# x in two contiguous loads, and neighbouring chunks of adj in loads of 2 MB

## The chip, the cores and the metric

One core of a Trainium2 chip (trn2) runs the kernel. The metric is the device time of one launch in microseconds; before, the median of three runs was 926.6 us (926.42 to 927.37).

## The reference

N is 8192 and D is 64; everything is float32. adj is symmetric in its pattern only, not in its values.

```python
x   = layernorm(x + (adj @ x) @ weight)             # [8192, 64]
a   = adj + eye(N)
deg = a.sum(axis=1)
dinv = where(deg > 0, deg ** -0.5, 0)
x   = layernorm(x + ((dinv[:, None] * a * dinv[None, :]) @ x) @ W)
```

## The kernel before

adj (256 MB) is cut into 8 row blocks of 1024 rows, each of 32 chunks of 256 columns; a chunk is 1 MB, 128 partitions with 8 KB each. SBUF holds 17 chunks in slots; x transposed (2 MB) lies in the last two slots until its products are taken. SyncE issues all loads in the order of first use, and each waits until the matmuls that last read its slot are done (the semaphore chunk_used, counted in steps of the plan). The plan mixes uses of a chunk for layer 1, uses for layer 2 where the features of that block are ready, and batches of two chunks ("direct" and "sums") that serve both layers with fewer products, for which VectorE adds the quadrants in place. A block of adj whose rows' second layer can't be taken yet is loaded again later: 340 loads in all for 256 chunks. TensorE begins with the products of x (L414) and then runs the products with adj (L423) to the end.

Of the kernel before, what the change touches and what calls it, by code (L numbers as in the profile page):

```python
# [44 lines left out]
P = 128  # L45
EPS = 1e-5
TINY = 1.1754944e-38
CHUNK_TILES = 2
BATCH = 2
SLOTS = 17  # L50
X_SLOTS = 2
# [2 lines left out]
FIRST_FILL = 7  # L54
SECOND_FILL = 1
LAST_FILL = 5
X_LOADS = 4
COLS = 512
BLOCK = 2 * COLS
GROUP = 2  # L60
# [118 lines left out]
def chunks_of(step):  # L179

    if step[0] == "use":
        return [(step[3], step[4])]
    return [(step[1], step[2] * BATCH + u) for u in range(BATCH)]
# [8 lines left out]
def place_loads(streams, per_block):  # L192


    def name(step, chunk):
        b, c = chunk
        return b, c, step[0] == "use" and step[1] == 2 and c // per_block >= b + 2

    uses = {}
    for n, step in enumerate(streams):  # L200
        for chunk in chunks_of(step):
            uses.setdefault(name(step, chunk), []).append(n)
    free = [(0 if s < SLOTS - X_SLOTS else 1, s) for s in range(SLOTS)]
    loads, load_of, current, count = [], [], {}, [0] * SLOTS
    for n, step in enumerate(streams):
        load_of.append([])
        for chunk in chunks_of(step):
            key = name(step, chunk)
            if uses[key][0] == n:
                free.sort()  # L210

                near = [abs(s - loads[load][2]) < 16 for _, s in free for load in load_of[n][-1:]]
                after, s = free.pop(near.index(True) if near else 0)
                assert after <= n
                count[s] += 1
                current[key] = len(loads)
                loads.append((*chunk, s, count[s], after))
                free.append((uses[key][-1] + 1, s))
            load_of[n].append(current[key])
    return loads, load_of  # L220


def place_banks(plan):


    parts, ends, latest, emptied = [], 0, {}, {}
    for step in plan:
        if step[0] == "use":
            bank = step[2]
            parts.append([bank not in latest, False, emptied.pop(bank, 0)])  # L230
            latest[bank] = parts[-1]
        elif step[0] in ("direct", "sums"):
            parts.append(None)
        elif step[0] == "end":
            ends += 1
            latest.pop(step[2])[1] = True
            emptied[step[2]] = ends
    return parts


def two_layers(nc, adj_chunks, xT_halves, params, out):
    n_chunks = adj_chunks.shape[0]
    D = out.shape[3]
    N = 2 * xT_halves.shape[1]
    BLOCKS = N // BLOCK
    TILES = N // P
    BT = BLOCK // P
    HT = BT // 2
    CHUNKS = TILES // CHUNK_TILES
# [2 lines left out]

    plan = make_plan(BLOCKS, CHUNKS // BLOCKS)
    streams = [step for step in plan if step[0] in ("use", "direct", "sums")]
    loads, load_of = place_loads(streams, CHUNKS // BLOCKS)
    parts = place_banks(plan)
    turns = [step[1:] for step in plan if step[0] == "turn"]

    ones_turned = [n + 1 for n, (layer, _, _) in enumerate(turns) if layer == 1]
    batches = [step[1:] for step in streams if step[0] == "direct"]  # L260

    direct_done = [n + 1 for n, step in enumerate(streams) if step[0] == "direct"]
    batch_done = [n + 1 for n, step in enumerate(streams) if step[0] == "sums"]

    with ExitStack() as ctx:
        def sb(name, shape):
            return ctx.enter_context(nc.sbuf_tensor(name, shape, F32))
# [4 lines left out]
        def sem(name):  # L272
            return ctx.enter_context(nc.semaphore(name))


        slots = sb("slots", [P, SLOTS, CHUNK_TILES, BLOCK])

        xT = slots[:, SLOTS - X_SLOTS:SLOTS].rearrange("p s k i -> p (s k i)")
# [46 lines left out]
        weights_loaded = sem("weights_loaded")  # L325
        x_loaded = [sem(f"x_loaded{i}") for i in range(X_LOADS)]
        slot_loaded = [sem(f"slot_loaded{s}") for s in range(SLOTS)]
# [46 lines left out]
        @block.sync  # L374
        def _(sp):
            sp.dma_start(params_sb, params).then_inc(weights_loaded, 16)
            for i in range(X_LOADS):
                part = slice(i * N // 2 // X_LOADS, (i + 1) * N // 2 // X_LOADS)
                sp.dma_start(xT[:, part], xT_halves[:, part]).then_inc(x_loaded[i], 16)
            waited = 0  # L380
            for b, c, s, _, after in loads:
                if after > waited:
                    sp.wait_ge(chunk_used, after)
                    waited = after
                sp.dma_start(slots[:, s], adj_chunks[b * CHUNKS + c]).then_inc(slot_loaded[s], 16)

        @block.tensor
        def _(pe):
# [18 lines left out]
            for q in range(GROUPS):  # L407
                if q % (GROUPS // X_LOADS) == 0:
                    pe.wait_ge(x_loaded[q // (GROUPS // X_LOADS)], 16)
                if q >= 2:  # L410
# [87 lines left out]
            n_stream = n_turn = n_loaded = z_known = n_direct = n_sums = 0  # L498
            for step in plan:
                if step[0] == "turn":  # L500
                    turn(step[1], step[2], n_turn)
                    n_turn += 1
                if step[0] not in ("use", "direct", "sums"):
                    continue
                slots_of = [loads[load][2] for load in load_of[n_stream]]
                for load in load_of[n_stream]:
                    if load == n_loaded:
                        _, _, s, nth, _ = loads[load]
                        pe.wait_ge(slot_loaded[s], 16 * nth)
                        n_loaded += 1  # L510
                if step[0] == "use":
                    _, layer, bank, b, c = step
                    first, last, emptied = parts[n_stream]
                    if layer == 2 and c * CHUNK_TILES // BT == z_known:
                        z_known += 1
                        pe.wait_ge(z_ready, z_known)
                    if emptied:
                        pe.wait_ge(agg_copied, emptied)
                    if first and bank in D_BANK + E_BANK:
                        pe.wait_ge(combined, BLOCKS - 1)  # L520
                    mm = use(layer, bank, slots_of[0], c, first, last)
                else:
                    _, b, n = step
                    first, last = n == 0, n == b * BT // CHUNK_TILES // BATCH - 1
                    if step[0] == "direct":
                        if n * BATCH * CHUNK_TILES // BT == z_known:
                            z_known += 1
                            pe.wait_ge(z_ready, z_known)
                        if first and b > 1:
                            pe.wait_ge(combined, b - 1)  # L530
                        if first:
                            pe.wait_ge(rows_read, ones_turned[b - 1])
                        mm = direct(n_direct, n, slots_of, first, last)
                        n_direct += 1
                    else:
                        mm = sums(n_sums, slots_of, first, last)
                        n_sums += 1
                mm.then_inc(chunk_used, 1)
                n_stream += 1
# [82 lines left out]
        def _(dve):  # L622
# [62 lines left out]

            def sum_quads(i):

                s0, s1 = sorted(loads[load][2] for load in load_of[direct_done[i] - 1])
                two = slots[:, s0:s1 + 1:s1 - s0]
                a11, a21 = two[:, :, 0, 0:COLS], two[:, :, 0, COLS:2 * COLS]  # L690
                a12, a22 = two[:, :, 1, 0:COLS], two[:, :, 1, COLS:2 * COLS]
                dve.wait_ge(chunk_used, direct_done[i])
                v.tensor_tensor(a22, a21, a22, ALU.add).then_inc(quads_summed, 1)  # L693
                v.tensor_tensor(a21, a11, a21, ALU.subtract).then_inc(quads_summed, 1)  # L694
                dve.wait_ge(quads_summed, 4 * i + 2)
                v.tensor_tensor(a11, a22, a11, ALU.subtract).then_inc(quads_summed, 1)  # L696
                dve.wait_ge(quads_summed, 4 * i + 3)
                v.tensor_tensor(a12, a12, a11, ALU.subtract).then_inc(quads_summed, 1)  # L698
# [88 lines left out]
            n_stream = n_direct = n_end = n_turn = n_one = n_final = 0  # L787
            for step in plan:
# [10 lines left out]
                elif step[0] == "end":  # L799
                    _, layer, bank, b, _ = step  # L800
# [8 lines left out]
                elif step[0] == "turn":  # L809
                    _, layer, b, final = step  # L810
# [44 lines left out]
```

## Time and profile before

| what | value |
|---|---|
| median of three runs | 926.6 us |
| the profiled execution | 927.19 us, span 925.4 us |
| PE busy | 891.5 us (96%) |
| DVE busy | 525.1 us (57%) |
| DMA moved | 362.09 MB, mean 391 GB/s |
| queue of the loads | 49,680 packets, 95.1% of 16 engines |
| chain that ended last | PE 77%, DMA 16%, DVE 5% |
| adj loads | 340 of 1024 KB, median 11.4 us from issue to landing |
| x loads | 4 of 512 KB, median 6.8 us |

The span is the stretch from the first to the last instruction. PE is TensorE, DVE VectorE. A share of the chain counts each stretch for what the last instruction was in the end waiting for; "DMA" in it is the time from a load's issue to its landing, queueing behind earlier loads included.

### The profile page before, as it was taken

The numbers are of one execution on the slowest core, as the hardware profiler recorded it, in microseconds if no ns is written. First come the engines' busy times: TensorE is split into PE (matmuls) and PEld (weight loads), VectorE is DVE, ScalarE is ACT, GpSimd is POOL, SyncE is SP. The second block draws the span as 40 slices with busy tenths as digits, with TensorE's granted clock in tenths as the row PEclk, the third lists the DMA queues.
The fourth block names the chain that finished last, engine by engine and source line by source line (L and its number), as shares of the span: only waits on it lengthen the run. The fifth ranks groups of instructions, "written<-read, shape, count | busy, mean of one in ns | idle before, by whom it ended". The sixth has DMA issues, their size and how long they took to land.

```text
span 925.4 us, 17692 instructions
## 1 busy us (share of the span) xinstructions
PE 891.5 (96%) x8032; PEld 284.0 (31%) x8032; DVE 525.1 (57%) x903; ACT 51.1 (6%) x113; POOL 0.2 (0%) x4
## 2 busy tenths in 40 slices
PE   7997799899999999999999999999999999999996
PEld 4331233223333333333333333233323233333331
DVE  3100341545457663874759748588864977763553
ACT  2100100000000000000100010000010000000121
POOL 0000000000000000000000000000000000000000
PEclk9999999999999999999999999999999999999999
DMA  9999999999999989999899996999979999999994
GB/s 352 422 419 422 421 420 421 420 420 420 421 384 422 420 360 382 399 420 422 316 422 385 397 408 257 408 379 395 398 274 391 402 382 401 398 405 420 421 422 202
DMA packets 50907, 362.09 MB, mean 391 GB/s; under 512 B 5648, under 2 KB 5776, under 8 KB 7312
## 3 DMA queue, kind: packets, MB, share of 16 engines
q1 hardware_dynamic: 49680, 358.86, 95.1%
q10 hardware_dynamic: 1152, 2.10, 0.6%
q8 instruction: 63, 1.03, 0.4%
q14 instruction: 12, 0.10, 0.0%
HBM read 358.84 MB, written 2.10 MB: 390 GB/s over the span
## 4 chain that ended last, share of the span: by engine, by line
PE 77%; DMA 16%; DVE 5%; ACT 1%; issue 1%; SPq 0%; DVEq 0%; ACTq 0%
PE banks_ps L423 72%; DMA slots<-adj_chunks 15%; PE banks_ps L414 3%; DVE agg_sb L711 2%; DVE held L711 2%; PE banks_ps L487 1%; PE banks_ps L493 1%; ACT held L585 0%; ACT agg_sb L582 0%; DVE work L758 0%; DMA work<-params 0%; DVE g L769 0%; DVE agg_sb L805 0%; DVE work L766 0%; DVE g L781 0%
## 5 line engine op out<-in xcount | busy, mean ns | idle before, releaser
L423 PE MATMUL banks_ps<-slots,yz 128*32 128x512 f32 x5952 | 708.4, 593 | 18.0 <-DMA slots<-adj_chunks 13.6
L423 PEld LDWEIGHTS banks_ps<-slots,yz 128*32 128x32 f32 x5952 | 204.5, 110 | 422.3 <-issue 379.9
L423 PE MATMUL banks_ps<-slots,mixes 128*32 128x512 f32 x1792 | 252.1, 592 | 0.0
L693 DVE TENSOR_TENSOR slots<-slots 128x1024 f32<-128x1024 f32 x56 | 68.5, 1224 | 111.0 <-PE banks_ps L423 110.8
L423 PEld LDWEIGHTS banks_ps<-slots,mixes 128*32 128x32 f32 x1792 | 71.3, 110 | 168.1 <-issue 162.1
L711 DVE TENSOR_TENSOR agg_sb<-agg_sb,banks_ps 32x512 f32<-32x512 f32 x56 | 38.4, 686 | 73.1 <-ACT held L585 71.5
L698 DVE TENSOR_TENSOR slots<-slots 128x1024 f32<-128x1024 f32 x56 | 68.6, 1225 | 1.9
L696 DVE TENSOR_TENSOR slots<-slots 128x1024 f32<-128x1024 f32 x56 | 68.6, 1225 | 1.9
L694 DVE TENSOR_TENSOR slots<-slots 128x1024 f32<-128x1024 f32 x56 | 68.2, 1219 | 0.0
L727 DVE TENSOR_TENSOR g<-banks_ps,g 128x512 f32<-128x512 f32 x8 | 5.5, 692 | 93.0 <-PE banks_ps L493 93.0
L711 DVE TENSOR_TENSOR held<-held,banks_ps 32x512 f32<-32x512 f32 x56 | 38.3, 684 | 1.8
L758 DVE TENSOR_TENSOR work<-banks_ps,dinv 128x256 f32<-128x256 f32 x40 | 16.9, 422 | 29.4 <-PE banks_ps L487 28.8
L594 ACT COPY agg_sb<-banks_ps 128x512 f32<-128x512 f32 x14 | 8.2, 586 | 441.5 <-PE banks_ps L423 441.5
L805 DVE TENSOR_TENSOR agg_sb<-banks_ps,held 128x512 f32<-128x512 f32 x7 | 4.8, 692 | 45.8 <-PE banks_ps L423 45.7
L414 PE MATMUL banks_ps<-work,slots 128*128 128x384 f32 x64 | 23.8, 531 | 0.8 <-DVE from_agg L658 0.8
L582 ACT COPY agg_sb<-banks_ps 32x512 f32<-32x512 f32 x14 | 8.1, 575 | 205.4 <-PE banks_ps L423 189.7
L684 DVE TENSOR_TENSOR mixes<-yz,mixes 128x128 f32<-128x128 f32 x56 | 16.4, 292 | 1.9
L493 PE MATMUL banks_ps<-from_agg,agg_sb 64*128 64x128 f32 x128 | 13.7, 285 | 2.9 <-DVE agg_sb L805 2.9
L679 DVE TENSOR_TENSOR mixes<-yz 128x128 f32<-128x128 f32 x56 | 16.0, 285 | 0.3
L414 PEld LDWEIGHTS banks_ps<-work,slots 128*128 128x128 f32 x64 | 12.4, 204 | 11.8 <-DVE yz L666 3.5
L682 DVE TENSOR_TENSOR mixes<-yz,mixes 128x128 f32<-128x128 f32 x56 | 15.9, 284 | 0.0
L680 DVE TENSOR_TENSOR mixes<-yz 128x128 f32<-128x128 f32 x56 | 15.9, 284 | 0.0
(62 smaller groups left out, 180.9 us busy)
## 6 DMA issues: line engine op xcount, KB each, us to landing
slots<-adj_chunks SPq DMA_DIRECT2D x340, 1024.0 KB, 11.4
slots<-xT_halves SPq DMA_DIRECT2D x4, 512.0 KB, 6.8
out<-g ACTq DMA_DIRECT2D x8, 256.0 KB, 7.3
work<-params SPq DMA_DIRECT2D x1, 224.0 KB, 2.7
```

The costliest lines, as they stand in the source:

```text
L414: mm = pe.matmul(banks_ps[:, BANKS - 4 + q % 2 * GROUP + k, 0:6 * D], xT[:, col:col + P], from_x, start=True, stop=True)
L423: return pe.matmul(banks_ps[quarter(q), bank, :], stationary, moving, start=first, stop=last)
L493: mm = pe.matmul(tiles_ps[:, a * HT + q, :], agg_sb[half(a), q * P:(q + 1) * P], from_agg[half(a), :], start=True, stop=True)
L679: v.tensor_tensor(t1, f1, e1, ALU.subtract).then_inc(features_mixed, 1)
L680: v.tensor_tensor(t3, f2, f1, ALU.subtract).then_inc(features_mixed, 1)
L684: v.tensor_tensor(t4, e2, t2, ALU.subtract).then_inc(features_mixed, 1)
L693: v.tensor_tensor(a22, a21, a22, ALU.add).then_inc(quads_summed, 1)
L694: v.tensor_tensor(a21, a11, a21, ALU.subtract).then_inc(quads_summed, 1)
L696: v.tensor_tensor(a11, a22, a11, ALU.subtract).then_inc(quads_summed, 1)
L698: v.tensor_tensor(a12, a12, a11, ALU.subtract).then_inc(quads_summed, 1)
L711: added = v.tensor_tensor(into[quarter(to)], into[quarter(of)], banks_ps[quarter(where[layer]), bank[layer], :], ALU.add)
L758: scaled = v.tensor_tensor(mixed[:, tiles], rows_ps[:, a], over_features(db[:, tiles]), ALU.mult)
```

## The change

x is laid out in the DRAM tensor as two parts, each contiguous, and comes in two loads of 1 MB (8 KB per partition) in place of four of 512 KB whose rows of 4 KB were cut from rows of 16 KB. The chunks of the first two row blocks lie in pairs, a pair contiguous per partition. place_loads takes an even chunk and the odd one behind it in one load of 2 MB (16 KB per partition) when two neighbouring slots are both free at least 6 steps before the first use; otherwise a chunk of these blocks comes alone, as half of a pair (8 KB rows at a pitch of 16 KB). The other six blocks are loaded as before. The waits of TensorE are once per load. Matmuls, their order, and the work of the other engines stay.

```diff
@@ -54,7 +54,9 @@
 FIRST_FILL = 7
 SECOND_FILL = 1
 LAST_FILL = 5
-X_LOADS = 4
+X_LOADS = 2
+PAIRED = 2
+PAIR_LEAD = 6
 COLS = 512
 BLOCK = 2 * COLS
 GROUP = 2
@@ -192,6 +194,8 @@
 def place_loads(streams, per_block):
 
 
+
+
     def name(step, chunk):
         b, c = chunk
         return b, c, step[0] == "use" and step[1] == 2 and c // per_block >= b + 2
@@ -200,24 +204,35 @@
     for n, step in enumerate(streams):
         for chunk in chunks_of(step):
             uses.setdefault(name(step, chunk), []).append(n)
-    free = [(0 if s < SLOTS - X_SLOTS else 1, s) for s in range(SLOTS)]
-    loads, load_of, current, count = [], [], {}, [0] * SLOTS
+    free = {s: (0 if s < SLOTS - X_SLOTS else 1) for s in range(SLOTS)}
+    loads, load_of, in_slot, current, count = [], [], [], {}, [0] * SLOTS
+
+    def load(n, first, chunks, after, s):
+        assert after <= n
+        count[s] += 1
+        for u, key in enumerate(chunks):
+            current[key] = len(loads), s + u
+            free[s + u] = uses[key][-1] + 1
+        loads.append((*first, len(chunks), s, count[s], after))
+
     for n, step in enumerate(streams):
         load_of.append([])
+        in_slot.append([])
         for chunk in chunks_of(step):
             key = name(step, chunk)
             if uses[key][0] == n:
-                free.sort()
-
-                near = [abs(s - loads[load][2]) < 16 for _, s in free for load in load_of[n][-1:]]
-                after, s = free.pop(near.index(True) if near else 0)
-                assert after <= n
-                count[s] += 1
-                current[key] = len(loads)
-                loads.append((*chunk, s, count[s], after))
-                free.append((uses[key][-1] + 1, s))
-            load_of[n].append(current[key])
-    return loads, load_of
+                b, c = chunk
+                after, s = min((max(free[s], free[s + 1]), s) for s in range(SLOTS - 1))
+                if b < PAIRED and c % 2 == 0 and after <= n - PAIR_LEAD:
+                    load(n, chunk, (key, (b, c + 1, key[2])), after, s)
+                elif key not in current:
+
+                    near = [s for s in free if all(abs(s - other) < 16 for other in in_slot[n])]
+                    after, s = min((free[s], s) for s in near)
+                    load(n, chunk, (key,), after, s)
+            load_of[n].append(current[key][0])
+            in_slot[n].append(current[key][1])
+    return loads, load_of, in_slot
 
 
 def place_banks(plan):
@@ -238,10 +253,10 @@
     return parts
 
 
-def two_layers(nc, adj_chunks, xT_halves, params, out):
-    n_chunks = adj_chunks.shape[0]
+def two_layers(nc, adj_pairs, adj_chunks, xT_parts, params, out):
+    n_chunks = 2 * adj_pairs.shape[0] + adj_chunks.shape[0]
     D = out.shape[3]
-    N = 2 * xT_halves.shape[1]
+    N = 2 * X_LOADS * xT_parts.shape[2]
     BLOCKS = N // BLOCK
     TILES = N // P
     BT = BLOCK // P
@@ -252,7 +267,7 @@
 
     plan = make_plan(BLOCKS, CHUNKS // BLOCKS)
     streams = [step for step in plan if step[0] in ("use", "direct", "sums")]
-    loads, load_of = place_loads(streams, CHUNKS // BLOCKS)
+    loads, load_of, in_slot = place_loads(streams, CHUNKS // BLOCKS)
     parts = place_banks(plan)
     turns = [step[1:] for step in plan if step[0] == "turn"]
 
@@ -376,13 +391,19 @@
             sp.dma_start(params_sb, params).then_inc(weights_loaded, 16)
             for i in range(X_LOADS):
                 part = slice(i * N // 2 // X_LOADS, (i + 1) * N // 2 // X_LOADS)
-                sp.dma_start(xT[:, part], xT_halves[:, part]).then_inc(x_loaded[i], 16)
+                sp.dma_start(xT[:, part], xT_parts[i]).then_inc(x_loaded[i], 16)
             waited = 0
-            for b, c, s, _, after in loads:
+            for b, c, chunks, s, _, after in loads:
                 if after > waited:
                     sp.wait_ge(chunk_used, after)
                     waited = after
-                sp.dma_start(slots[:, s], adj_chunks[b * CHUNKS + c]).then_inc(slot_loaded[s], 16)
+                if b < PAIRED:
+                    pair = adj_pairs[(b * CHUNKS + c) // 2]
+                    sp.dma_start(slots[:, s:s + chunks], pair[:, c % 2:c % 2 + chunks]
+                                 ).then_inc(slot_loaded[s], 16)
+                else:
+                    sp.dma_start(slots[:, s], adj_chunks[(b - PAIRED) * CHUNKS + c]
+                                 ).then_inc(slot_loaded[s], 16)
 
         @block.tensor
         def _(pe):
@@ -502,10 +523,10 @@
                     n_turn += 1
                 if step[0] not in ("use", "direct", "sums"):
                     continue
-                slots_of = [loads[load][2] for load in load_of[n_stream]]
+                slots_of = in_slot[n_stream]
                 for load in load_of[n_stream]:
                     if load == n_loaded:
-                        _, _, s, nth, _ = loads[load]
+                        *_, s, nth, _ = loads[load]
                         pe.wait_ge(slot_loaded[s], 16 * nth)
                         n_loaded += 1
                 if step[0] == "use":
@@ -685,7 +706,7 @@
 
             def sum_quads(i):
 
-                s0, s1 = sorted(loads[load][2] for load in load_of[direct_done[i] - 1])
+                s0, s1 = sorted(in_slot[direct_done[i] - 1])
                 two = slots[:, s0:s1 + 1:s1 - s0]
                 a11, a21 = two[:, :, 0, 0:COLS], two[:, :, 0, COLS:2 * COLS]
                 a12, a22 = two[:, :, 1, 0:COLS], two[:, :, 1, COLS:2 * COLS]
@@ -827,10 +848,14 @@
 
 
     adj = np.asarray(adj).reshape(blocks, BLOCK, chunks, CHUNK_TILES, P)
-    adj_chunks = np.ascontiguousarray(adj.transpose(0, 2, 4, 3, 1)).reshape(
-        blocks * chunks, P, CHUNK_TILES, BLOCK)
+    adj_pairs = np.ascontiguousarray(
+        adj[:PAIRED].reshape(PAIRED, BLOCK, chunks // 2, 2, CHUNK_TILES, P)
+        .transpose(0, 2, 5, 3, 4, 1)).reshape(PAIRED * chunks // 2, P, 2, CHUNK_TILES, BLOCK)
+    adj_chunks = np.ascontiguousarray(adj[PAIRED:].transpose(0, 2, 4, 3, 1)).reshape(
+        (blocks - PAIRED) * chunks, P, CHUNK_TILES, BLOCK)
     xT = np.asarray(x).T
     xT_halves = np.concatenate([xT[:, :N // 2], xT[:, N // 2:]], axis=0)
+    xT_parts = xT_halves.reshape(P, X_LOADS, N // 2 // X_LOADS).transpose(1, 0, 2)
     w0, w1 = np.asarray(L0_gnn_weight), np.asarray(L1_gnn_W)
 
     expand = np.eye(D, dtype=np.float32)
@@ -842,7 +867,7 @@
         both_halves(np.concatenate([w0.T, w1.T, cent, expand, expand.T], axis=1)),
         np.eye(P, dtype=np.float32)], axis=1)
 
-    arrays = {"adj_chunks": adj_chunks, "xT_halves": np.ascontiguousarray(xT_halves),
+    arrays = {"adj_pairs": adj_pairs, "adj_chunks": adj_chunks, "xT_parts": np.ascontiguousarray(xT_parts),
               "params": params}
     nc = bacc.Bacc("TRN2", target_bir_lowering=False, num_devices=1)
     args = [nc.dram_tensor(name, a.shape, F32, kind="ExternalInput").ap()
```

## Rows read from the trace of the kernel before

**Rows 1.** Windows: us; busy us of PE, PEld, DVE, ACT, POOL; TensorE clock; DMA share; GB/s.

```profile
2.00:8.00 6.00, 2.87 (x19) 1.89 (x20) 1.34 (x6) 1.63 (x6) 0.00 (x0) 1.00 0.94 290
12.00:14.00 2.00, 2.00 (x7) 1.05 (x6) 0.36 (x2) 0.92 (x3) 0.00 (x0) 1.00 1.03 434
30.00:190.00 160.00, 142.50 (x1274) 44.86 (x1276) 40.51 (x82) 5.87 (x10) 0.00 (x0) 1.00 1.01 421
```

**Rows 2.** The chain of waits: start us, us, what.

```profile
6.53 23.84 PE banks_ps L414 x64
...
53.45 30.98 DMA slots<-adj_chunks
...
189.20 13.08 PE banks_ps L423 x120
...
885.39 29.58 DMA slots<-adj_chunks
```

**Rows 3.** The waits from 189 to 800 us: total us, times, longest us.

```profile
PE banks_ps L423 <- DMA slots<-adj_chunks: 0.4, 1, 0.4
```

## The prediction

> Until 189 us the loads of adj set the pace. From 30 to 190 us the DMA engines are busy throughout at 421 GB/s, so one chunk of 1 MB lands every 2.5 us, and TensorE stands still for 17.5 of the 160 us [rows 1]. The chain of waits lies mostly on adj loads from 53.45 to 189.20 us and mostly on matmuls after that, up to a last load that lands at 914.97 us [rows 2]. So what the loads gain before 189 us moves the gapless matmuls behind them forward, and the tail with them, as its loads wait for slots that matmuls release.
>
> First term, x. While its 2 MB come in rows of 4 KB, from 2 to 8 us, the engines are 94% busy but move 290 GB/s; against 421 that is 0.79 MB, or 1.9 us. I take 1.2 us of it back. The first half now waits for 1 MB, but the first product of x waits for the weights until 6.53 us, so this should cost nearly nothing [rows 1, 2].
>
> Second term, rows of 16 KB. An 8 KB row takes an engine 8192 x 16 / 421 = 311 ns. No row here prices a 16 KB row; the 434 GB/s of 12 to 14 us suggest that up to 3% is to be had. My estimate is 1% over the 180 us, 1.8 us, for not every load can be paired [rows 1].
>
> Against this, a pair starts only when both slots are free and is used only when 2 MB have landed: up to 2.5 us later for its first chunk, felt where the loads stop setting the pace and at reloads of the first two blocks, which queue behind less. I charge 0.7 us. Sum: 926.6 - 1.2 - 1.8 + 0.7, about 924.3 us.
>
> The strongest way to the other side: rows of 16 KB run no faster, while pairs hold two slots and reorder the slots for the whole plan, so that reloads after 200 us, where TensorE now waits for loads only 0.4 us up to 800 [rows 3], come late several times by 1 to 2 us; that ends at 930 us.
>
> I predict 924.3 us, 8 times in 10 between 920.5 and 928.0; faster by over 0.2% 0.62, within 0.2% 0.20, slower by over 0.2% 0.18.

## The result and the profile after

Over 21 runs each, the changed kernel takes 928.52 us (927.46 to 930.17) and the kernel before 926.82 us. The ratio is 1.0015, 95% interval 1.0009 to 1.0021: the change is 0.15% slower. The profiled execution took 928.23 us with a span of 926.5 us, 1.1 us more than before.

The page of the changed kernel, sections 3 (the queue of the loads: packets, MB, share of the 16 engines), 4 (the chain) and 6 (loads: count, KB each, median us from issue to landing):

```profile
q1 hardware_dynamic: 43344, 358.86, 94.6%
...
PE 82%; DMA 11%; DVE 5%; ACT 1%; issue 1%; SPq 0%; DVEq 0%; ACTq 0%
...
slots<-adj_chunks SPq DMA_DIRECT2D x232, 1024.0 KB, 10.2
slots<-adj_pairs SPq DMA_DIRECT2D x42, 2048.0 KB, 16.2
slots<-adj_pairs SPq DMA_DIRECT2D x24, 1024.0 KB, 11.5
slots<-xT_parts SPq DMA_DIRECT2D x2, 1024.0 KB, 6.0
```

TensorE's share of the chain rose from 77% to 82% and that of the DMA fell from 16% to 11%, as a change that speeds up the loads should show it. A load counts 144 packets in either kernel, the pairs of 2 MB too: 49,680 is 345 x 144, and 43,344 is 301 x 144. A row of 16 KB is thus one packet, as a row of 8 KB is. The 42 pairs save 42 x 144 of the 6,336 packets, and the two loads of x the other 288.

The windows of the changed kernel that answer to [rows 1] (columns as there):

```profile
2.00:8.00 6.00, 3.05 (x19) 2.07 (x20) 1.34 (x6) 1.63 (x6) 0.00 (x0) 1.00 1.02 395
...
30.00:190.00 160.00, 144.73 (x1303) 48.02 (x1306) 40.52 (x82) 6.33 (x12) 0.00 (x0) 0.99 1.00 422
32.00:110.00 78.00, 70.38 (x640) 23.48 (x640) 9.15 (x28) 2.71 (x4) 0.00 (x0) 1.00 1.00 426
```

While x comes in, 395 GB/s flow where it was 290. From 32 to 110 us it is 426 where the kernel before has 421:

```profile
32.00:110.00 78.00, 70.40 (x632) 22.12 (x628) 8.57 (x26) 2.72 (x4) 0.00 (x0) 1.00 1.01 421
```

The chain of waits of the changed kernel, which answers to [rows 2] (the first piece is the start of the products of x, the next the longest wait for a pair, then the first matmuls of the gapless stretch, and below those of the end):

```profile
6.34 24.61 PE banks_ps L435 x64
...
74.01 36.50 DMA slots<-adj_pairs
...
186.46 13.08 PE banks_ps L444 x120
```

```profile
794.88 39.62 PE banks_ps L444 x368
...
836.13 20.74 PE banks_ps L444 x192
...
884.05 31.96 DMA slots<-adj_chunks
...
916.06 1.97 PE banks_ps L444 x16
```

The gapless matmuls begin at 186.46 us where it was 189.20, 2.74 us earlier. At 836.13 us the lead is still there, for the same piece of 192 matmuls starts at 838.88 us in the kernel before:

```profile
838.88 20.74 PE banks_ps L423 x192
```

Yet the last load lands at 916.01 us (884.05 + 31.96), and it was 914.97. So 2.7 us were won early and 3.8 us (2.75 + 1.04) lost in the last 80 us. The stretch from 189 to 800 us, [rows 3], isn't where they went, for the changed kernel has no wait for a load there: its waits after 190 us all come after 900 us. From 190 us to the end, total us, times, longest us, in the changed kernel and then in the kernel before:

```profile
PE banks_ps L444 <- DMA slots<-adj_chunks: 3.4, 5, 1.0
```

```profile
PE banks_ps L423 <- DMA slots<-adj_chunks: 0.5, 1, 0.5
```

Where the time went is seen in what the DMA engines did. Windows of the changed kernel and then of the kernel before:

```profile
812.00:814.00 2.00, 2.00 (x24) 0.65 (x20) 0.00 (x0) 0.00 (x0) 0.00 (x0) 1.00 0.90 360
814.00:816.00 2.00, 2.00 (x24) 0.65 (x20) 0.00 (x0) 0.32 (x1) 0.00 (x0) 1.00 0.66 274
816.00:818.00 2.00, 2.00 (x24) 0.52 (x16) 0.00 (x0) 1.93 (x4) 0.00 (x0) 1.00 0.02 8
818.00:820.00 2.00, 2.00 (x24) 0.65 (x20) 1.85 (x3) 0.05 (x1) 0.00 (x0) 1.00 0.00 0
820.00:822.00 2.00, 2.00 (x24) 0.65 (x20) 1.91 (x4) 0.00 (x0) 0.00 (x0) 1.00 1.03 246
822.00:904.00 82.00, 82.00 (x752) 26.19 (x744) 40.78 (x107) 10.59 (x25) 0.00 (x0) 1.00 1.01 423
904.00:916.00 12.00, 8.69 (x76) 1.76 (x68) 3.16 (x11) 1.14 (x3) 0.00 (x0) 1.00 0.86 356
```

```profile
812.00:814.00 2.00, 2.00 (x24) 0.63 (x20) 1.93 (x3) 0.00 (x0) 0.00 (x0) 1.00 1.03 414
814.00:816.00 2.00, 2.00 (x24) 0.54 (x19) 0.73 (x1) 0.00 (x0) 0.00 (x0) 1.00 0.93 360
816.00:818.00 2.00, 2.00 (x24) 0.65 (x20) 0.00 (x0) 0.00 (x0) 0.00 (x0) 1.00 0.95 348
818.00:820.00 2.00, 2.00 (x24) 0.62 (x20) 0.00 (x0) 1.52 (x3) 0.00 (x0) 1.00 0.99 369
820.00:822.00 2.00, 2.00 (x24) 0.55 (x20) 1.13 (x2) 0.78 (x2) 0.00 (x0) 1.00 0.99 414
822.00:904.00 82.00, 82.00 (x752) 26.33 (x748) 42.66 (x109) 10.59 (x25) 0.00 (x0) 1.00 1.01 422
904.00:916.00 12.00, 11.47 (x108) 3.33 (x104) 3.92 (x12) 1.14 (x3) 0.00 (x0) 1.00 0.69 287
```

From 816 to 820 us the DMA engines of the changed kernel stand still (shares 0.02 and 0.00); in the ten microseconds shown they move 1.8 MB against 3.8 MB. From 822 to 904 us both kernels load at full rate, 423 and 422 GB/s (the last loads run out after about 912 and 910 us), so nothing can be caught up, and TensorE runs dry from 904 to 916 us (8.69 us busy of 12 against 11.47). The timeline of SyncE in the changed kernel shows what the queue waited for (start us, us, what is issued, how often):

```profile
780.61 30.24 SPq L405 DMA_DIRECT2D slots<-adj_chunks  x12
819.11 2.04 SPq L402 DMA_DIRECT2D slots<-adj_pairs  x2
821.19 1.99 SPq L405 DMA_DIRECT2D slots<-adj_chunks  x4
```

Nothing is issued between 810.85 us (780.61 + 30.24) and 819.11 us, when a pair goes out. By the plan of loads, which place_loads works out, this pair is chunks 24 and 25 of block 0, first used in step 356. As single loads, in the kernel before, they waited for steps 345 and 346. As a pair they wait for the first two neighbouring slots that are both free, and that is at step 349; the rule of 6 steps of lead admits it, as 356 - 349 = 7. All later loads stand behind it in SyncE's order.

### The profile page after: what moved, and what is told of

Same layout as the page of the kernel before. It is cut to its first block, busy times and chain, and to the rows that moved or that the text cites. A ratio compares the mean times of both kernels' runs of the same rounds, so it can differ in the third digit from the quotient of the medians.

```text
span 926.5 us, 17645 instructions
## 1 busy us (share of the span) xinstructions
PE 892.2 (96%) x8032; PEld 286.1 (31%) x8032; DVE 524.9 (57%) x903; ACT 51.0 (6%) x113; POOL 0.2 (0%) x4
## 3 DMA queue, kind: packets, MB, share of 16 engines
q1 hardware_dynamic: 43344, 358.86, 94.6%
q8 instruction: 63, 1.03, 0.4%
## 4 chain that ended last, share of the span: by engine, by line
PE 82%; DMA 11%; DVE 5%; ACT 1%; issue 1%; SPq 0%; DVEq 0%; ACTq 0%
PE banks_ps L444 77%; DMA slots<-adj_pairs 6%; DMA slots<-adj_chunks 5%; PE banks_ps L435 3%; DVE agg_sb L732 2%; DVE held L732 2%; PE banks_ps L508 1%; PE banks_ps L514 1%; ACT held L606 0%; ACT agg_sb L603 0%; DVE work L779 0%; DVE g L790 0%; DMA work<-params 0%; DVE agg_sb L826 0%; DVE work L787 0%
```

## Experiments

All four ran on one chip, where the kernel before took 927.26 us (22 runs). The expected times had been set against 926.8 us. Taken by their ratios to that, the four kernels come to 923.9, 925.0, 930.3 and 925.4 us, all within the range expected; the plain medians of the first, second and fourth lie 0.1 to 0.4 us above theirs.

**Late pairs undone.** The changed kernel, and pairs only for loads first used before step 340.

```diff
-                if b < PAIRED and c % 2 == 0 and after <= n - PAIR_LEAD:
+                if n < 340 and b < PAIRED and c % 2 == 0 and after <= n - PAIR_LEAD:
```

> The changed kernel with no pairs among the loads first used from plan step 340 on (the last 60 of 400 steps); those six pairs are single loads again, everything else of the change stays. My theory: the change gains 2.7 us before 190 us and keeps them to 800 us, and the first late pair, which waits for step 349 where a single load waited for 345, leaves the DMA engines without work from about 815.5 to 820.5 us, which the tail can't make up. Then this kernel ends near 924.0 us (923.5 to 924.6), the windows from 810 to 820 us have no slice under 300 GB/s, and the last load lands 2.5 to 3 us earlier than before the change. Rival: the tail pays for the other slots that the whole plan now uses, or for single loads cut out of pairs (pitch 16 KB); then it stays at 927.5 to 928.5 us.

Measured: 924.68 us median (6 runs, 923.61 to 926.51), ratio 0.9969 [0.9957, 0.9981]. Its windows:

```profile
110.00:115.00 5.00, 1.91 (x16) 0.46 (x12) 0.00 (x0) 0.00 (x0) 0.00 (x0) 0.80 1.04 439
115.00:120.00 5.00, 5.00 (x28) 1.32 (x24) 0.73 (x1) 0.00 (x0) 0.00 (x0) 0.51 1.00 423
120.00:125.00 5.00, 5.00 (x53) 1.51 (x45) 4.90 (x8) 0.00 (x0) 0.00 (x0) 1.00 0.52 144
...
816.00:818.00 2.00, 2.00 (x24) 0.65 (x20) 0.00 (x0) 0.00 (x0) 0.00 (x0) 1.00 0.98 389
818.00:820.00 2.00, 2.00 (x27) 0.54 (x20) 0.00 (x0) 1.85 (x4) 0.00 (x0) 1.00 1.01 418
```

The hole at 816 to 820 us is gone (389 and 418 GB/s), and the change is now faster than the kernel before: undoing six pairs of 42 turns +0.15% into -0.31%. The six late pairs thus cost about 4.3 us by the ratios (3.0 to 5.5, an estimate from their intervals). The rival, that the other slots of the whole plan or the single loads cut from pairs cost the time, falls: other slots are used here too, and there are more such single loads, 36 where it was 24. One sign that was expected did not come: the last load was to land 2.5 to 3 us earlier than in the kernel before, and in the profiled execution it lands at 914.28 us, 0.7 us earlier. That execution, at 926.51 us, is the slowest of the six, and it hardly has the early gain: its gapless matmuls start at 188.87 us, 0.3 us earlier than before. The first three windows show a disturbance that is not in the kernel before. TensorE was busy for only 1.91 us from 110 to 115 us, as there, but its clock was granted at 0.80 and then at 0.51 in the next 5 us, which is the lower of its levels (1.2 GHz in place of 2.4) for nearly all of them. Then the DMA engines fell to 144 GB/s from 120 to 125 us, which is 3.3 us of loading at 423 GB/s (an estimate). That slots came free later and the queue ran short is the likely link; no run tests it.

**x alone.** The kernel before, with x in two contiguous loads.

```diff
-X_LOADS = 4
+X_LOADS = 2
...
-                sp.dma_start(xT[:, part], xT_halves[:, part]).then_inc(x_loaded[i], 16)
+                sp.dma_start(xT[:, part], xT_parts[i]).then_inc(x_loaded[i], 16)
```

> The kernel before with x in two contiguous loads and nothing else of the change. From the two traces, 0.67 MB more have been moved by 10 us, which is 1.6 us at 421 GB/s. If x carries most of the early gain: 925.2 us (924.7 to 925.6) and matmuls after 190 us some 1.6 us earlier. If the pairs carry it: 926.3 us or more.

Measured: 925.73 us (11 runs), ratio 0.9981 [0.9973, 0.9990], 1.8 us less than before by the ratio.

```profile
2.00:8.00 6.00, 2.93 (x19) 1.98 (x20) 1.34 (x6) 1.63 (x6) 0.00 (x0) 1.00 1.00 387
32.00:110.00 78.00, 70.98 (x640) 22.77 (x632) 9.08 (x27) 2.71 (x4) 0.00 (x0) 1.00 1.01 421
110.00:115.00 5.00, 2.64 (x16) 1.00 (x20) 0.00 (x0) 0.00 (x0) 0.00 (x0) 0.76 1.01 421
115.00:120.00 5.00, 5.00 (x44) 1.69 (x40) 3.07 (x3) 0.00 (x0) 0.00 (x0) 0.90 1.01 418
120.00:125.00 5.00, 5.00 (x52) 1.88 (x48) 2.64 (x6) 0.00 (x0) 0.00 (x0) 1.00 1.01 421
```

387 GB/s in place of 290 while x comes in, and 421 after that as before. By the ratios x gives 1.8 us of the 2.9 us that x and the pairs without the late six give. In the trace the gapless matmuls start at 188.05 us, 1.15 us earlier than before where 1.6 was expected, and that lead too reaches the end (the last matmuls with adj end 1.9 us earlier). The clock dips here too (0.76 and 0.90), but the DMA engines stay at 418 to 421 GB/s.

**One load issued late.** The kernel before, with the load for step 356 held until step 349.

```diff
+                if n == 356:
+                    after = 349
                 current[key] = len(loads)
```

> The kernel before with one number changed: the load of chunk 24 of block 0 for step 356 waits for plan step 349, as it does in the changed kernel, where it waited for 345. No pairs, x as before, slots as before. My theory (the late issue alone makes the loss): the DMA engines stand still for 4 to 6 us around 817 to 823 us and the time is 930.0 to 931.5 us. Rival (2 MB loads or other slots make the loss): within 0.5 us of 926.8 us.

Measured: 930.78 us (5 runs), ratio 1.0038 [1.0025, 1.0051], 3.5 us more than before.

```profile
818.00:820.00 2.00, 2.00 (x24) 0.65 (x20) 0.00 (x0) 1.62 (x3) 0.00 (x0) 1.00 0.26 111
820.00:822.00 2.00, 2.00 (x24) 0.58 (x20) 1.23 (x2) 0.68 (x2) 0.00 (x0) 1.00 0.00 0
822.00:824.00 2.00, 2.00 (x24) 0.59 (x20) 1.91 (x4) 0.00 (x0) 0.00 (x0) 1.00 0.53 127
824.00:826.00 2.00, 2.00 (x24) 0.65 (x20) 1.91 (x4) 0.00 (x0) 0.00 (x0) 1.00 1.00 418
```

No pair, no other slot, no other row length: one issue held back, with all loads behind it in SyncE's order, makes the same hole (shares 0.26, 0.00 and 0.53) and costs 3.5 us (2.3 to 4.7 by the interval). That agrees with the 3.8 us which the changed kernel loses at its end. The last load lands 3.5 us later than before, at 918.47 us:

```profile
888.90 29.57 DMA slots<-adj_chunks
```

**Pairs with rows of 8 KB.** As the first experiment (without the six late pairs), but adj lies in DRAM as before, so each partition of a pair is two runs of 8 KB.

```diff
...
-                    pair = adj_pairs[(b * CHUNKS + c) // 2]
-                    sp.dma_start(slots[:, s:s + chunks], pair[:, c % 2:c % 2 + chunks]
-                                 ).then_inc(slot_loaded[s], 16)
+                sp.dma_start(slots[:, s:s + chunks],
+                             adj_chunks[at:at + chunks].rearrange("u p k i -> p u k i")
+                             ).then_inc(slot_loaded[s], 16)
```

> As the changed kernel without the late pairs, with the same 2 MB loads, waits and slots, but adj lies in DRAM as before, so that each partition of a pair is read as two runs of 8 KB. If the length of the rows gives the higher rate (427 against 421 GB/s from 32 to 110 us): 421 GB/s there and 925.0 to 925.6 us, as with x alone. If fewer and larger loads give it: 427 GB/s and 923.5 to 924.6 us, as with rows of 16 KB.

Measured: 925.98 us (11 runs), ratio 0.9985 [0.9976, 0.9994], as with x alone.

```profile
32.00:110.00 78.00, 68.79 (x628) 22.75 (x624) 9.08 (x27) 2.71 (x4) 0.00 (x0) 1.00 1.01 421
110.00:115.00 5.00, 1.93 (x20) 0.47 (x16) 0.00 (x0) 0.00 (x0) 0.00 (x0) 1.00 1.00 418
115.00:120.00 5.00, 5.00 (x52) 1.89 (x48) 2.93 (x3) 0.00 (x0) 0.00 (x0) 1.00 1.01 416
120.00:125.00 5.00, 5.00 (x52) 1.82 (x48) 2.78 (x6) 0.00 (x0) 0.00 (x0) 1.00 1.01 410
```

421 GB/s from 32 to 110 us, with the same 36 loads of 2 MB (and 48,816 packets where the first experiment has 44,208): the higher rate comes from the length of the rows and not from fewer loads. In time the step from these runs to the first experiment is 925.98 to 924.68 us; the intervals of the two ratios overlap, so the 1.3 us are less sure than the rates.

## Why the prediction was wrong

The forecast was 924.3 us (920.5 to 928.0), faster; the kernel takes 928.52 us and is 0.15% slower than before. The two gains that it named exist, and the step that failed is the price of a pair: it was put at 0.7 us, and the six late pairs alone cost about 4.3 (without them the kernel is 0.31% faster than before, with them 0.15% slower).

- **Main cause.** In the last stage a pair of 2 MB must wait for two neighbouring slots, until plan step 349 where a single load went at step 345. All loads behind it wait too. The DMA engines have hardly any work from 816 to 820 us (8 and 0 GB/s), and from 822 to about 912 us they are fully busy (423 GB/s to 904 us), so the hole is never filled. With the six last pairs undone the kernel takes 924.68 us, 0.31% less than before; with that one issue held back in the kernel before, and nothing else changed, 3.5 us are lost (930.78 us against 927.26). So runs show the cause in both directions.
- **Price of a pair, put at 0.7 us: the step that failed.** The prediction did name the wait for two free slots, but it counted only the later landing of the first chunk of a pair, up to 2.5 us, which TensorE hid: it waits for no load from 190 to 900 us. The real price is that the wait for the second slot stops the whole queue just before the stage in which the DMA engines are the limit to the end: 3.8 us between the matmuls' lead of 2.75 us at 836 us and a last landing that is 1.04 us late.
- **Early gain carried to the end: right only where no load is held back.** The prediction said that the tail moves forward with the matmuls, since its loads wait for slots that matmuls release. All matmuls from 186 to 836 us do run 2.7 us earlier. With x alone changed, the matmuls' lead of 1.15 us at 188 us is 1.9 us at the end; with the six late pairs undone, 0.3 us become 0.7. In the changed kernel the lead is lost, because a pair waits for a later release than its first chunk did.
- **Gain of x, put at 1.2 us.** Right. x alone gives 1.8 us by its ratio, and 1.2 lies in its interval (0.9 to 2.5 us). While x comes in, the rate went from 290 to 395 GB/s, four fifths of the gap to 421. That the larger first load would cost nearly nothing held: the products of x start at 6.34 us, and it was 6.53. It is close, though: with x alone changed, the last thing that they waited for was x itself, landed at 6.33 us.
- **Gain of 16 KB rows, put at 1% over 180 us, 1.8 us.** The rate is right and the time unsure. The sign that it was taken from was not one: the stretch of 434 GB/s from 12 to 14 us shows a busy share of 1.03, and 434 / 1.03 is 421 again. Still, the rate rose by 1.2%, from 421 to 426 GB/s from 32 to 110 us, and the same loads with 8 KB rows show 421. In time the rows gave about 1 us beyond x alone (924.68 us with the change less its six last pairs, against 925.73 us with x alone; the intervals overlap). By these rates two rows of 8 KB take an engine 2 x 311.3 = 622.7 ns and one of 16 KB 615.4 ns: some 7 ns for each packet saved, an estimate. The Trainium skill, "DMA: Bandwidth & Descriptors", section "Why small descriptors are slow (HBM only)", names a fixed cost per packet of about 3 cycles and calls joining consecutive descriptors worthwhile only up to 256 B. The rates here fit a cost per packet, but differ on where it stops to matter: from 8 to 16 KB it was still worth 1.2%, where the DMA engines are the limit.
- **The strongest way to the other side.** It looked for reloads of the first blocks that come late because a pair holds two slots, each of 1 to 2 us at TensorE, and ended at 930 us. Place and reason were nearly right: the pair that is held back is such a reload. But its premise, that rows of 16 KB run no faster, was wrong, and the loss was one idle stretch of the DMA engines, felt by TensorE only 85 us later.

## What to carry to other kernels

Where loads are issued in order and the DMA engines are the limit from some point to the end, a stretch in which their queue is empty in that stage, or just before it, is paid for nearly in full: here the engines did without work for 4 to 5 us, and 3.5 to 3.8 us were lost. So a merged load there should not wait for more than its first part did. A rule for merging should ask whether the queue still holds work at that time, not only how many steps remain until the first use. Look for the loss in the share and rate of the DMA engines by short windows: TensorE's own waits appear much later and in another place.

## What the runs showed of the hardware

From 2 to 8 us, rows of 4 KB at a pitch of 16 KB came at 290 GB/s with the engines 94% busy, and contiguous rows of 8 KB at 387 to 399 in the four kernels that have them, so a high busy share doesn't mean a high rate. Which of the two, length or pitch, makes the difference wasn't tried.

TensorE's granted clock falls between 110 and 120 us in some of the profiled executions, one per kernel, after waits for loads that are much alike in all (1.9 to 2.6 of the 5 us from 110 us busy). By windows of 5 us it is 0.80 and 0.51 in the changed kernel without its late pairs, 0.93 and 0.72 in the changed kernel, 0.76 and 0.90 with x alone, 0.92 and 0.74 with the one load issued late, and 1.00 throughout in the kernel before and in that with pairs of 8 KB rows. Whether that goes by kernel or by execution isn't shown. With single loads a dip left the DMA rate at 418 to 428 GB/s. In the two kernels with rows of 16 KB the rate fell for the 5 us after it, to 282 GB/s (granted clock 0.93 and 0.72) and to 144 (0.80 and 0.51); pairs of 8 KB rows, with no dip, kept 410. That pairs leave a shorter queue, which such a delay then empties, fits these rows; it wasn't tested by a run of its own.
